# A graph network layer on one core: the one-hots of a dense group as one tensor_tensor over its eight tiles

## The chip, the core and the metric

The kernel runs on one core of a Trainium2 chip. Its time is the device time of one execution in microseconds (us): 1362.35 us, the median of 3 runs (1359.41 to 1364.01).

A core has engines that run side by side and meet at semaphores. TensorE (PE in the profile, its weight loads PEld) multiplies matrices into PSUM. VectorE (DVE) and ScalarE (ACT) work elementwise on SBUF and PSUM. GpSimd (POOL) does elementwise work too, and it issues the indirect DMAs here. SyncE (SP) issues most other transfers. Each engine takes its instructions in the order of the program.

## The reference

There are 6250 nodes with 64 features and 200000 edges, sorted by `dst`. What is computed, with its names:

```python
h = relu(layernorm(x))
row, col = src, dst                              # edge_index = stack([src, dst])
msg = concat([h[col], edge_attr], axis=1)        # 200000 x 128
msg = maximum(msg @ W1a + b1a, 0) @ W1b + b1b    # 200000 x 64
summed = segment_sum(msg, row)                   # into 6250 nodes, by src
agg = summed / maximum(counts, 1)[:, None]
out = maximum(concat([h, agg], axis=1) @ W2a + b2a, 0) @ W2b + b2b
result = x + out
```

The gather by `dst` is easy, since the edges are sorted by it. The sum by `src` is the hard part: each edge's row has to reach an arbitrary node.

## The kernel before, in words

**Preparation (to about 90 us).** The layer norm, the table of `h @ W1a`'s upper half, and for every edge of the dense part (960 columns of 128 edges, `DT`) the bucket of nodes that it belongs to and its rank there. From these comes `pos`, an f32 number per edge: the place among 384 (`BLOCKS * P`) at which the edge's row is to be put. In lines 1428 and 1430 `pos` is finished by two instructions: edges that don't fit get `FAR` (1024) added for each of their key, so that they match no place, and then `place` is added.

**The loop (some 127 cycles).** Edges come in two kinds of groups. 120 *dense* groups have 8 tiles of 128 edges (names with `d` or `DN`), 101 *sparse* groups have 6 tiles (`s` or `S`). A cycle handles a dense group `t`, in five of six cycles also a sparse group `s`, and sums the nodes of the dense group of 7 cycles before (`BEHIND`). For both kinds PE computes the first layer into `z_ps` and ScalarE applies the relu. Then the kinds differ.

- *Sparse group.* DVE builds a matrix that tells which edges of a tile have equal `src` (`same_src`, line 1218: one 16-bit tensor_tensor over six tiles), and splits the rows into bf16 parts (`split_rows`, line 1229). PE combines equal ones (line 1693), ScalarE copies the result to `vv` (line 976), DVE picks one edge of each set of equals and writes its index `sidx` (`pick_first`, lines 1247 and 1252). POOL then issues one indirect DMA per tile (line 744), which adds the rows of `vv` to a table in DRAM at the places in `sidx`: six *scatters* a sparse group. `vv` and `sidx` have four buffers (`VR`), so ScalarE may copy a group when the group four before it has been scattered (line 792 tells this). Four tables are used in turn, and a scatter waits until the one before it into the same table has landed.
- *Dense group.* DVE builds the one-hot matrix `oh1` of the places (`slots`, lines 1253 to 1262): for each of 8 tiles, 384 columns, 1 where the column's number equals the edge's place. PE multiplies with it (`route`, line 1704), which moves each row to its place; ScalarE copies the result (line 987), DMAs move it to a lane of its bucket, and 7 cycles later DVE builds one-hots of nodes (`locals_of`, line 1270, and `nodes`, line 1279), PE sums by them (line 1719), and DVE adds to `dense` (line 1287).

**The order.** It is written out by hand: each engine has a function `cycle` that calls the steps. On DVE a cycle runs: `nodes` (second half), `pick_first`, `hot` and `same_src` of the sparse group after next, `split_rows`, `hot` of the dense group after next, `split_dense` in two of five cycles (line 1240), `add_sums` of the first half, `slots` of the next dense group, `locals_of`, `nodes` (first half), `add_sums` of the second half. `oh1` has one buffer: `slots(t+1)` waits until `route(t)` is done, and `route(t+1)` waits for `slots_ready`, which the last of the eight instructions raises.

**The end (from about 1275 us).** The last seven cycles only sum nodes. Then the tables are added (on POOL, lines 884 and 886), divided by the counts, and the second layer is computed.

Of the kernel before, what the change touches and what calls it, by code (L numbers as in the profile page):

```python
# [6 lines left out]
P = 128  # L7
S, DN = 0, 1
# [3 lines left out]
TILES = (6, SIDES * SUB)  # L12
# [4 lines left out]
DENSE = MACROS * MACRO  # L17
SPARSE = -(-(N_EDGES - DENSE * GE[DN]) // GE[S])
DT = DENSE * TILES[DN]
# [9 lines left out]
BLOCKS = BUCKETS // SIDES  # L29
# [43 lines left out]
SPILL_AFTER = 13  # L73
OPEN = (SPARSE - LATE) * TILES[S] + SPILL
FAR = 1024.0
VECTOR = tuple(1 <= g <= MACRO or g % 5 in (1, 3) for g in range(DENSE + 1))
VECTOR_UP_TO = tuple(sum(VECTOR[:g]) for g in range(DENSE + 1))
FILLS = tuple(tuple(divmod(2 * f + i, BLOCKS) for i in range(2)) for f in range(SIDES * BLOCKS // 2))
# [28 lines left out]
def done(n):  # L107

    return n + START
# [80 lines left out]
def gnn_kernel(nc, x, e_t, e_rows, src_col, dst_col, src_row, dst_row, weights, row_biases, out):  # L190
    f32, i32, i16, bf16 = mybir.dt.float32, mybir.dt.int32, mybir.dt.int16, mybir.dt.bfloat16
    ALU, ACT, AX = mybir.AluOpType, mybir.ActivationFunctionType, mybir.AxisListType
# [3 lines left out]
    with ExitStack() as ctx:  # L196
        def sb(name, shape, dt=f32):
            return ctx.enter_context(nc.sbuf_tensor(name, shape, dt))
# [7 lines left out]
        def sems(names):  # L206
            return [sem(name) for name in names.split()]
# [25 lines left out]
        iota = sb("iota", [P, LOCAL], i16)  # L233
# [15 lines left out]
        oh1 = sb("oh1", [P, TILES[DN], BLOCKS * P], bf16)  # L249
# [4 lines left out]
        def words(first, n, parts=P):  # L254
            assert first + n <= AREA
            return area[0:parts, first:first + n]


        def loop_words(first, n):
            assert first + n <= LOOP  # L260
            return loop[:, first:first + n]
# [18 lines left out]
        place = loop_words(0, DT)  # L280
# [15 lines left out]
        key = words(0, DT)  # L296
# [12 lines left out]
        over = oh1_words[:, 2 * DT:3 * DT]  # L309
        assert DT >= LOCAL and 3 * DT <= TILES[DN] * BLOCKS * P  # L310
        pos = rank[:, 0:DT]
        digits = rank[:, DT:2 * DT].bitcast(bf16).rearrange("p (k g c) -> p k g c", k=TILES[DN], c=2)

        def stage_words(first, n):
# [84 lines left out]
        def rows3(kind, g):  # L399

            at = g.mod(MR) * TILES[DN] if kind == DN else 0
            return r3[kind][:, at:at + TILES[kind], :]

        def halves(kind, g):
# [36 lines left out]
        slots_ready, routing, routed_ready, local_ready, nodes_ready, summing, summed = sems(  # L441
            "slots_ready routing routed_ready local_ready nodes_ready summing summed")
# [13 lines left out]
        def on_vector(kind, g):  # L456

            return kind == S or VECTOR[g.base]

# [20 lines left out]
        def following(kind, g, n=1):  # L480

            return g.base + n < (DENSE if kind == DN else SPARSE)
# [12 lines left out]
        with nc.Block() as block:  # L495
# [568 lines left out]
            def _(dve):  # L1064
                steps = [0]

                def step(ins):

                    steps[0] += 1
                    ins.then_inc(dve_step, 1)  # L1070
                    dve.wait_ge(dve_step, steps[0])
# [104 lines left out]
                for b in range(BUCKETS):  # L1176
                    dve.wait_ge(ranks_raw, b + 1)
                    if b:
# [11 lines left out]
                                                    op0=ALU.mult, op1=ALU.add))  # L1190
# [52 lines left out]
                def pick_first(g):  # L1243

                    b, slot = g.mod(2), g.mod(VR)
                    dve.wait_ge(rows_ready, done(g.value(1)))
                    nc.vector.scalar_tensor_tensor(out=pick[:, b, :], in0=vv[:, slot, :, W], scalar=limit[:, 0:1],
                                                   in1=src_t[:, g.base * TILES[S]:(g.base + 1) * TILES[S]], op0=ALU.is_lt,
                                                   op1=ALU.mult).then_inc(pick_ready, 1)
                    dve.wait_ge(pick_ready, done(g.value(1)))  # L1250
                    dve.wait_ge(groups_ended, done(g.value(1 - VR)))
                    nc.vector.tensor_scalar(sidx[:, slot, :], pick[:, b, :], trash[:, 0:1], None, ALU.add).then_inc(sidx_ready, 1)

                def slots(t):

                    dve.wait_ge(routing, done(t.times(len(FILLS))))
                    if t.base == 0:
                        nc.vector.tensor_copy(rows3(DN, t)[:, :, DIG:DIG + 2],
                                              digits.rearrange("p k g c -> p k (g c)")[:, :, bass.ds(t.times(2), 2)])
                    for k in range(TILES[DN]):  # L1260
                        ins = nc.vector.tensor_scalar(oh1[:, k, :], iota[:, 0:BLOCKS * P], pos[:, bass.ds(t.value(k * DENSE), 1)], None, ALU.is_equal)  # L1261
                    ins.then_inc(slots_ready, 1)

                def locals_of(n):

# [8 lines left out]
                def nodes(n, h):  # L1274
                    dve.wait_ge(local_ready, done(n.value(1)))
                    units = units_of(PER * n.mod(MACRO) + h)
                    for g in range(MACRO):
                        at = h * MACRO + g
                        nc.vector.tensor_scalar(oh2[h][:, g, 0:units * P], iota[:, 0:units * P], local[:, n.mod(2), at:at + 1], None,  # L1279
                                                ALU.is_equal).then_inc(nodes_ready, 1)  # L1280
# [16 lines left out]
                def add_bias():  # L1297
                    dve.wait_ge(x_back, 16 * len(node_parts(x, 0, NTURNS)))
                    b2b = rowb[:, 1:2, :].to_broadcast([P, NT, D])
                    nc.vector.tensor_tensor(xs[:, 0:NT, :], xs[:, 0:NT, :], b2b, ALU.add).then_inc(xb_ready, 1)  # L1300
# [78 lines left out]
                def fast():  # L1379
                    spill_steps = {0: spill_decode, 1: spill_slots, 3: spill_edge, 7: spill_keys, 11: spill_split, 13: spill_first}  # L1380

                    def cycle(s, n, t, routes, sums_too):
                        if t.base == DENSE + 2:
                            add_bias()
                        if t.base in spill_steps:
                            spill_steps[t.base]()
                        now = t.plus(-BEHIND)
                        if sums_too:
                            nodes(now, 1)
                        if n and s.base:  # L1390
                            pick_first(s)
                        if n and following(S, s, 2):
                            hot(S, s.plus(2))
                            same_src(s.plus(2))
                        if n and following(S, s):
                            split_rows(s.plus(1))
                        if routes and following(DN, t, 2):
                            hot(DN, t.plus(2))
                        if routes and following(DN, t) and on_vector(DN, t.plus(1)):
                            split_dense(t.plus(1))  # L1400
                        if t.base == 9:
                            spill_same(0)
                        if t.base == 12:
                            spill_out()
                        if sums_too:
                            add_sums(now, 0)
                        if routes and following(DN, t):
                            slots(t.plus(1))
                        if -1 <= now.base < DENSE - 1:
                            locals_of(now.plus(1))  # L1410
                            nodes(now.plus(1), 0)
                        if t.base == 8:
                            spill_turned()
                        if t.base == 9:
                            spill_same(1)
                        if t.base == 10:
                            spill_relu()
                        if sums_too:
                            add_sums(now, 1)

                    hot(S, Count(0))
                    same_src(Count(0))
                    hot(DN, Count(0))
                    split_rows(Count(0))
                    hot(S, Count(1))
                    hot(DN, Count(1))
                    pick_first(Count(0))
                    step(nc.vector.scalar_tensor_tensor(out=pos, in0=key, scalar=FAR, in1=pos, op0=ALU.mult, op1=ALU.add))
                    dve.wait_ge(place_step, PLACED)
                    step(nc.vector.tensor_tensor(pos, pos, place, ALU.add))  # L1430
                    dve.wait_ge(lane_step, 13)
                    slots(Count(0))
                    same_src(Count(1))
                    for k in range(TABLES):
                        dve.wait_ge(scattered[k], 16)
                    cycles(cycle)
                    for m in range(MACRO):
                        add_early(m)
# [472 lines left out]
```

## Time and profile before

| | |
|---|---|
| median of 3 runs | 1362.35 us |
| the profiled execution | 1363.5 us, of which the span 1361.7 us |
| DVE busy | 1267.3 us, 93% |
| PE busy | 1221.0 us, 90% |
| POOL busy | 1075.7 us, 79% |
| ACT busy | 644.0 us, 47% |
| granted TensorE clock, mean | 0.964 of full |

The profile is of one execution. A row of a group gives the line, the engine, the operation, what it writes and reads, how often it ran (x), its busy time in us, the mean of one in ns, and after the bar the engine's idle time just before these instructions, with what ended it ("issue": nothing that the profile shows). In a timeline a row merges neighbours of one kind: start, time, line, count, and in brackets the idle time before it. Two instructions of one engine can overlap at their ends, so busy times of groups add up to a little more than the engine's.

### The profile page before, as it was taken

To read this page: it belongs to the slowest core of one execution; us is meant where nothing else is said; L and a number is where in the kernel's file an instruction comes from. 1 tells how busy PE (TensorE), PEld (TensorE's weight loads), DVE (VectorE), ACT (ScalarE), POOL (GpSimd) and SP (SyncE) were. 2 spreads that over 40 slices of the span, in tenths; PEclk is the share of its full clock that TensorE was granted. 3 is DMA by queue.
4 is the path that set the end of the run, shared out by engine and by line. 5 is a ranking of instruction groups with operands and counts; after the bars stand their busy time and mean duration, and the time that the engine had idled before them with its cause. 6 is when DMAs were issued, how large, how long until landed. Compare 5 with 4: busy or idle time off the path is not lost. (4 is left out here: it accounts for less than half of the span.)

```text
span 1361.7 us, 63658 instructions
## 1 busy us (share of the span) xinstructions
PE 1221.0 (90%) x26084; PEld 1164.2 (85%) x26084; DVE 1267.3 (93%) x3954; ACT 644.0 (47%) x1430; POOL 1075.7 (79%) x702
## 2 busy tenths in 40 slices
PE   4566799899999999998999999999998999999877
PEld 3455689898998989898998999899998999999765
DVE  7887799998999999999999999999998999999887
ACT  6324545454554545454454545454544545454205
POOL 3978888888888888888788878888788888888653
PEclk8779799999999999999999999999998999999989
DMA  5779898988999899898989989898998989997641
GB/s 146 280 186 222 175 186 177 202 164 169 198 187 204 179 194 183 181 199 164 214 166 193 192 185 205 174 207 173 204 184 155 206 180 201 179 213 142 171 128 49
DMA packets 243295, 249.00 MB, mean 183 GB/s; under 512 B 151959, under 2 KB 192664, under 8 KB 241848
## 3 DMA queue, kind: packets, MB, share of 16 engines
q1 hardware_dynamic: 141304, 181.65, 51.8%
q0 software_dynamic: 88256, 27.10, 24.9%
q10 hardware_dynamic: 13440, 36.14, 8.9%
q8 instruction: 207, 3.39, 1.0%
q14 instruction: 88, 0.72, 0.2%
HBM read 140.75 MB, written 31.76 MB: 127 GB/s over the span
## 5 line engine op out<-in xcount | busy, mean ns | idle before, releaser
L744 POOL DMA_INDIRECT sums<-vv,sidx x606 | 988.0, 1630 | 227.3 <-issue 163.8
L1719 PE MATMUL rank_ps<-area,loop 128*128 128x65 bf16 x17640 | 654.0, 194 | 10.4 <-DVE loop L1279 6.1
L1719 PEld LDWEIGHTS rank_ps<-area,loop 128*128 128x128 bf16 x17640 | 623.4, 98 | 18.0 <-DVE loop L1279 11.5
L1279 DVE TENSOR_SCALAR loop<-iota,local 128x512 bf16<-128x512 int16 (+1 forms) x1440 | 447.9, 377 | 4.2
L1704 PE MATMUL rank_ps<-r_d,oh 128*128 128x196 bf16 x2880 | 373.1, 252 | 43.1 <-issue 20.1
L1704 PEld LDWEIGHTS rank_ps<-r_d,oh 128*128 128x128 bf16 x2880 | 230.4, 98 | 72.2 <-issue 23.8
L1261 DVE TENSOR_SCALAR oh<-iota,rank 128x384 bf16<-128x384 int16 x960 | 267.0, 347 | 1.8 <-PE rank_ps L1704 1.8
L976 ACT ACTIVATE vv<-c_ps 128x396 f32<-128x396 f32 x101 | 50.5, 500 | 364.0 <-PE c_ps L1693 169.2
L987 ACT ACTIVATE loop<-rank_ps 128x392 bf16<-128x392 f32 x360 | 177.0, 496 | 51.9 <-PE rank_ps L1704 42.2
L987 ACT ACTIVATE staged<-rank_ps 128x392 bf16<-128x392 f32 x360 | 176.8, 498 | 42.3 <-PE rank_ps L1704 33.9
L965 ACT ACTIVATE r_d<-z_ps 128x512 f32<-128x512 f32 x258 | 154.3, 598 | 63.0 <-PE z_ps L1674 43.9
L1668 PE MATMUL z_ps<-wts,et_d 128*128 128x128 f32 x960 | 138.8, 288 | 4.8 <-DMA et_d<-in_e_t 2.1
L1287 DVE TENSOR_TENSOR dense<-rank_ps,dense 128x260 f32<-128x260 f32 x240 | 101.5, 423 | 27.0 <-PE rank_ps L1719 26.6
L1668 PEld LDWEIGHTS z_ps<-wts,et_d 128*128 128x128 f32 x960 | 118.6, 194 | 5.6 <-issue 4.6
L1229 DVE TENSOR_TENSOR r_s<-r_s 128x384 f32<-128x384 f32 x202 | 111.7, 553 | 3.8 <-ACT r_s L965 0.3
L1668 PE MATMUL z_ps<-wts,et_s 128*128 128x128 f32 x606 | 94.6, 294 | 0.0
L1668 PEld LDWEIGHTS z_ps<-wts,et_s 128*128 128x128 f32 x606 | 77.9, 196 | 0.0
L965 ACT ACTIVATE r_s<-z_ps 128x384 f32<-128x384 f32 x101 | 49.3, 488 | 54.3 <-PE z_ps L1674 53.2
L1693 PE MATMUL c_ps<-r_s,loop 128*128 128x64 bf16 (+1 forms) x1818 | 73.5, 194 | 1.0 <-issue 1.0
L1681 PE MATMUL z_ps<-r_d,minus_b 128*128 128x512 bf16 x138 | 55.6, 403 | 19.5 <-ACT r_d L965 19.4
L1240 DVE TENSOR_TENSOR r_d<-r_d 128x512 f32<-128x512 f32 x102 | 69.9, 685 | 1.8
L1210 DVE TENSOR_SCALAR hots_d<-ids_d,basew 128x1024 bf16<-128x1024 int16 x120 | 68.0, 567 | 3.1 <-DMA ids_d<-ids 3.1
(210 smaller groups left out, 881.2 us busy)
## 6 DMA issues: line engine op xcount, KB each, us to landing
ids_s<-ids SPq DMA_DIRECT2D x202, 192.0 KB
et_d<-in_e_t SPq DMA_DIRECT2D x120, 256.0 KB
ids_d<-ids SPq DMA_DIRECT2D x120, 256.0 KB
et_s<-in_e_t SPq DMA_DIRECT2D x101, 192.0 KB
area<-loop ACTq DMA_DIRECT2D x120, 147.0 KB
area<-loop SPq DMA_DIRECT2D x120, 147.0 KB
area<-staged SPq DMA_DIRECT2D x100, 147.0 KB
area<-staged ACTq DMA_DIRECT2D x80, 147.0 KB
```

What stands on the lines that cost most here:

```text
L744: nc.gpsimd.indirect_dma_start(out=sums[t][:, :], out_offset=bass.IndirectOffsetOnAxis(ap=index, axis=0), in_=rows, in_offset=None, comput ...
L965: nc.scalar.activation(rows3(kind, g)[:, :, PARTS[r]:PARTS[r] + D], z, ACT.Relu).then_inc(split_ready[kind], 1)
L987: nc.scalar.activation(staged[t.mod(2)][:, 2 * f:2 * f + 2, :], bank, ACT.Copy).then_inc(routed_ready, 1)
L1229: nc.vector.tensor_tensor(r3[S][:, :, PARTS[r + 1]:PARTS[r + 1] + D], r3[S][:, :, at:at + D], halves(S, g)[:, :, at:at + D], ALU.subtract) ...
L1240: nc.vector.tensor_tensor(rows[:, :, PARTS[r + 1]:PARTS[r + 1] + D], rows[:, :, at:at + D], halves(DN, g)[:, :, at:at + D], ALU.subtract). ...
L1261: ins = nc.vector.tensor_scalar(oh1[:, k, :], iota[:, 0:BLOCKS * P], pos[:, bass.ds(t.value(k * DENSE), 1)], None, ALU.is_equal)
L1279: nc.vector.tensor_scalar(oh2[h][:, g, 0:units * P], iota[:, 0:units * P], local[:, n.mod(2), at:at + 1], None, ALU.is_equal).then_inc(nod ...
L1287: nc.vector.tensor_tensor(part, l2_ps[h][:, 0:width], part, ALU.add).then_inc(summed, 1)
L1668: nc.tensor.matmul(z_ps[kind][:, j * P:(j + 1) * P], et[kind][:, slot, j * P:(j + 1) * P], wts[:, C_W1A_BOT:C_W1A_BOT + P], start=j == 0, ...
L1693: t = nc.tensor.matmul(c_ps[b][:, k * R:k * R + n], same[:, b, k, :], halves(S, g)[:, k, PARTS[r]:PARTS[r] + n], start=r == 0, stop=r == 2)
L1704: ins = nc.tensor.matmul(l1_ps[f % 2][:, i * RW:(i + 1) * RW], oh1[:, k, block * P:(block + 1) * P], halves(DN, t)[:, k, :], start=k == si ...
L1719: ins = nc.tensor.matmul(l2_ps[h][:, u * W:u * W + w], oh2[h][:, g % MACRO, u * P:(u + 1) * P], rows[:, PARTS[r]:PARTS[r] + w], start=g % ...
```

## The change

The eight tensor_scalar of `slots` become one tensor_tensor over all eight tiles: `iota` (the numbers 0 to 383, 16-bit) is read eight times, and the place of each edge is read over and over along a tile's 384 columns. For that `pos` is kept as 16-bit numbers, each twice in a row, in the room of the f32 number (`pos_pairs`), so that pairs of neighbouring columns are compared with a pair. The scalar read by the tensor_scalar was f32 and is gone. Ahead of the loop the two instructions that finish `pos` are written anew: the first one leaves `key * FAR + pos` in `key`; the second takes the smaller of that and 8192 (`NOWHERE`), adds `place`, and writes 960 x 2 numbers of 16 bit. The semaphore is raised by the one instruction.

```diff
+NOWHERE = 8192.0
...
         pos = rank[:, 0:DT]
+        pos_pairs = pos.bitcast(i16).rearrange("p (k g a) -> p k g a", k=TILES[DN], a=2)
...
-                    for k in range(TILES[DN]):
-                        ins = nc.vector.tensor_scalar(oh1[:, k, :], iota[:, 0:BLOCKS * P], pos[:, bass.ds(t.value(k * DENSE), 1)], None, ALU.is_equal)
-                    ins.then_inc(slots_ready, 1)
+                    shape = [P, TILES[DN], BLOCKS * P // 2, 2]
+                    nc.vector.tensor_tensor(oh1[:].rearrange("p k (h a) -> p k h a", a=2),
+                                            iota[:, 0:BLOCKS * P].rearrange("p (k h a) -> p k h a", k=1, a=2).to_broadcast(shape),
+                                            pos_pairs[:, :, t.base:t.base + 1, :].to_broadcast(shape), ALU.is_equal).then_inc(slots_ready, 1)
...
-                    step(nc.vector.scalar_tensor_tensor(out=pos, in0=key, scalar=FAR, in1=pos, op0=ALU.mult, op1=ALU.add))
+                    step(nc.vector.scalar_tensor_tensor(out=key, in0=key, scalar=FAR, in1=pos, op0=ALU.mult, op1=ALU.add))
                     dve.wait_ge(place_step, PLACED)
-                    step(nc.vector.tensor_tensor(pos, pos, place, ALU.add))
+                    step(nc.vector.scalar_tensor_tensor(out=pos.bitcast(i16).rearrange("p (c a) -> p c a", a=2),
+                                                        in0=key.rearrange("p (c a) -> p c a", a=1).to_broadcast([P, DT, 2]), scalar=NOWHERE,
+                                                        in1=place.rearrange("p (c a) -> p c a", a=1).to_broadcast([P, DT, 2]),
+                                                        op0=ALU.min, op1=ALU.add))
```

No step is put elsewhere. On DVE, in a cycle in the first part of the loop, the order stands so before (`oh` is the one-hot, `local` the numbers of nodes behind it, `dense` the sums):

```order
L1210 TENSOR_SCALAR hots_d<-ids_d,basew 128x1024
L1287 TENSOR_TENSOR dense<-rank_ps,dense 128x260
L1261 TENSOR_SCALAR oh<-iota,rank 128x384 x8
L1270 SCALAR_TENSOR_TENSOR local<-area 128x6x2
L1279 TENSOR_SCALAR loop<-iota,local 128x512 x6
```

and so in the changed kernel, whose lines are numbered two or three higher:

```order
L1212 TENSOR_SCALAR hots_d<-ids_d,basew 128x1024
L1290 TENSOR_TENSOR dense<-rank_ps,dense 128x260
L1263 TENSOR_TENSOR oh<-iota,rank 128x3072
L1273 SCALAR_TENSOR_TENSOR local<-area 128x6x2
L1282 TENSOR_SCALAR loop<-iota,local 128x512 x6
```

Eight instructions of 384 elements have become one of 3072, with the same neighbours.

## Rows read from the trace of the kernel before

**Rows 1.** The page's busy times: us (share of the span) xinstructions of each engine.

```profile
PE 1221.0 (90%) x26084; PEld 1164.2 (85%) x26084; DVE 1267.3 (93%) x3954; ACT 644.0 (47%) x1430; POOL 1075.7 (79%) x702
```

**Rows 2.** Two stretches: busy us (instructions) of PE, PEld, DVE, ACT, POOL; clock, DMA.

```profile
400.00:500.00 100.00, 96.08 (x2180) 93.22 (x2176) 98.11 (x313) 48.94 (x109) 82.69 (x52) 1.00 0.94 197
...
1000.00:1100.00 100.00, 94.47 (x2078) 91.66 (x2075) 94.16 (x304) 49.50 (x109) 81.74 (x51) 0.97 0.94 189
```

**Rows 3.** DVE's groups by line, 175 to 1250 us: the one-hots of places.

```profile
L1261 DVE TENSOR_SCALAR oh<-iota,rank 128x384 bf16<-128x384 int16 x867 | 242.3, 348 | 0.0
```

**Rows 4.** POOL's groups by line, 175 to 1250 us: the scatters.

```profile
L744 POOL DMA_INDIRECT sums<-vv,sidx x542 | 881.3, 1626 | 191.8 <-issue 146.7 <-DMA sums<-vv,sidx 40.8 <-DVE sidx L1252 4.0
```

**Rows 5.** Waits, 175 to 1250 us: total us, times, longest; ACT, DVE, POOL.

```profile
ACT vv L976 <- POOLq L792: 108.7, 19, 9.6
...
DVE dense L1287 <- PE rank_ps L1719: 23.8, 24, 2.8
DVE pick L1247 <- ACT vv L976: 1.5, 1, 1.5
...
POOL sums L744 <- DMA sums<-vv,sidx: 40.8, 58, 1.8
```

**Rows 6.** DVE's groups by line and form, the whole span.

```profile
L1261 DVE TENSOR_SCALAR oh<-iota,rank 128x384 bf16<-128x384 int16 x960 | 267.0, 347 | 1.8 <-PE rank_ps L1704 1.8
L1229 DVE TENSOR_TENSOR r_s<-r_s 128x384 f32<-128x384 f32 x202 | 111.7, 553 | 3.8 <-ACT r_s L965 0.3
...
L1240 DVE TENSOR_TENSOR r_d<-r_d 128x512 f32<-128x512 f32 x102 | 69.9, 685 | 1.8
...
L1218 DVE TENSOR_TENSOR loop<-ids_s,srcf 128x768 bf16<-128x768 int16 x101 | 55.4, 548 | 0.0
```

**Rows 7.** Timeline near 805 us, DVE and POOL: start, us, what.

```profile
804.29 2.29 DVE L1261 TENSOR_SCALAR oh<-iota,rank 128x384 bf16<-128x384 int16 x8
...
805.38 1.63 POOL L744 DMA_INDIRECT sums<-vv,sidx  x1 [0.30 <-issue]
```

**Rows 8.** Timeline near 820 us, DVE and POOL.

```profile
820.65 1.14 DVE L1229 TENSOR_TENSOR r_s<-r_s 128x384 f32<-128x384 f32 x2
...
820.65 1.96 POOL L744 DMA_INDIRECT sums<-vv,sidx  x1 [0.31 <-issue]
```

**Rows 9.** Timeline near 304 us, DVE and POOL.

```profile
304.16 0.55 DVE L1218 TENSOR_TENSOR loop<-ids_s,srcf 128x768 bf16<-128x768 int16 x1
304.63 1.14 DVE L1229 TENSOR_TENSOR r_s<-r_s 128x384 f32<-128x384 f32 x2
...
304.16 2.44 POOL L744 DMA_INDIRECT sums<-vv,sidx  x1 [0.90 <-DMA sums<-vv,sidx]
```

**Rows 10.** Timeline near 614 us, DVE and POOL.

```profile
613.49 1.40 DVE L1240 TENSOR_TENSOR r_d<-r_d 128x512 f32<-128x512 f32 x2
...
615.15 2.26 DVE L1261 TENSOR_SCALAR oh<-iota,rank 128x384 bf16<-128x384 int16 x8
617.33 0.17 DVE L1270 SCALAR_TENSOR_TENSOR local<-area 128x12 f32<-128x12 bf16 x1
...
614.13 1.55 POOL L744 DMA_INDIRECT sums<-vv,sidx  x1 [0.30 <-issue]
615.99 1.62 POOL L744 DMA_INDIRECT sums<-vv,sidx  x1 [0.30 <-issue]
```

**Rows 11.** Timeline ahead of the loop, DVE and POOL.

```profile
88.71 1.16 DVE L1430 TENSOR_TENSOR rank<-rank,loop 128x960 f32<-128x960 f32 x1
...
87.93 2.34 POOL L744 DMA_INDIRECT sums<-vv,sidx  x1 [5.38 <-DVE sidx L1252]
```

**Rows 12.** Timeline at the loop's end, POOL.

```profile
1305.57 1.55 POOL L744 DMA_INDIRECT sums<-vv,sidx  x1 [0.35 <-DMA sums<-vv,sidx]
1320.12 0.73 POOL L884 TENSOR_TENSOR area<-area 128x260 f32<-128x260 f32 x1 [13.01 <-DVE area L1594]
```

## The prediction, made before the changed kernel was run

> **What bounds the kernel now.** I read the page's busy shares first [rows 1]. VectorE (DVE) has 93% of the span, TensorE (PE) 90%, GpSimd (POOL) only 79%; by that row alone the change, which shortens DVE work, ought to pay. Two stretches of the loop [rows 2] say that DVE and PE are both at 94 to 98% there and that neither is clearly ahead. So I asked of each engine what it waits for, in the stretch from 175 to 1250 us, where 108 dense groups pass (867 one-hot instructions, eight a group [rows 3]).
>
> POOL gives the answer. Its only work there is one indirect DMA per tile of 128 edges, which adds rows to a table. In 1075 us it runs 542 of them, busy for 881.3 us, and idle for 191.8 [rows 4]; the two make 1073.1 of the 1075 us. Of the idle time 146.7 us is "issue", the 0.30 us between one scatter and the next [rows 7], and 40.8 us is waiting for earlier scatters to land. For DVE it waited 4.0 us in all. An engine whose every idle moment is its own is the one that sets the pace, whatever its busy share says. A scatter comes every 1.98 us (1075 / 542), six make a sparse group, and the other engines are held to that: ScalarE, which copies a sparse group's rows for POOL, waited 108.7 us for POOL to give a buffer back [rows 5]. DVE and PE are close behind, so DVE's own waits are small (23.8 us for PE, 1.5 us for those copies [rows 5]). But time saved on DVE alone can only lengthen its waits, as long as POOL gets no faster. The question is then what the change does to POOL.
>
> **What DVE does to a scatter.** A scatter takes 1.55 us when nothing disturbs it [rows 10] and 1.63 on average [rows 4]. The long ones can be set against what DVE ran just after they began. Around 820 us a scatter starts at 820.65, with the first of two tensor_tensor of line 1229 (both inputs in SBUF, 0.553 us each [rows 6]), and takes 1.96: 0.41 too much [rows 8]. The first tensor_tensor ends at 821.20, so the scatter asked for something at 820.65 + 0.55 - 0.41 = 0.14 us after its start and got it when DVE's instruction ended. At 304.16 it is the 16-bit tensor_tensor of line 1218, the very form that the change brings: the scatter takes 2.44, 0.89 too much, and 304.16 + 0.14 + 0.89 = 305.19 is the end of the next instruction, line 1229's first (304.63 + 0.55), which began 0.08 us before line 1218's ended [rows 9]. So a tensor_tensor with two SBUF inputs holds a scatter that asks during it until it ends, and through the next such one where that follows without a gap. A scatter that asks in the first moments is let by: the one of 614.13 asks at 614.27, 0.07 us into the second instruction of line 1240 (613.49 + 1.40 - 0.69 = 614.20), and takes 1.55 [rows 10].
>
> The eight tensor_scalar that are removed hardly hold it. The scatter of 805.38 starts inside their stretch (804.29 to 806.58) and takes 1.63, that of 615.99 likewise 1.62 [rows 7, 10]: 0.08 us, since a scatter gets in between two short instructions. The Trainium skill (SBUF — State Buffer, Who interferes with whom) states it more strictly: a tensor_scalar in a mode that uses both ports of the pair which DVE and GpSimd share blocks the other for the whole instruction. By that rule half of one instruction's 0.35 us [rows 6] would be lost per scatter already now, 0.17 in place of 0.08, and the sum below would come out some 12 us lower; the rows decide for 0.08.
>
> **The change part by part.**
> - Removed: eight tensor_scalar a group, 267.0 us for 960 [rows 6], 2.23 us a group.
> - Added: one tensor_tensor of 3072 elements. Lines 1229 and 1240, in f32, give 553 ns for 384 elements and 685 for 512 [rows 6]: 132 / 128 = 1.03 ns an element and 157 ns fixed. Line 1218, 16-bit with pairs as here, takes 548 for 768 [rows 6]: (548 - 157) / 768 = 0.51 an element, half. So 3072 elements take 157 + 3072 x 0.51 = 1.72 us at line 1218's rate, or 157 + 3072 x 1.03 = 3.32 at the f32 rate. I take 1.72, since types, pair layout and operation are those of line 1218. The next instruction can start 0.08 us before the end, so DVE gives up 1.64 for 2.23 us: 0.59 x 120 groups = 71 us less DVE work. None of it is on the path that sets the end; POOL is its cover. PE gets its one-hots at most 0.6 us earlier a group and waits later, for ScalarE, which waits for POOL.
> - What it costs POOL: a scatter is held if it asks between about 0.1 us after the instruction's start and its end, a stretch of 1.62 us. Scatters ask every 1.98 us, so 0.82 of the groups have one, and on average it waits half the stretch, 0.81: 0.66 us a group. The instruction behind it (line 1270, 0.17 us, both inputs in SBUF) begins 0.08 before its end [rows 10] and may hold the scatter on, as line 1229 did behind line 1218: 0.09, counted for half of the 0.82, 0.04. That is 0.70 us a group, 84 us for 120. What falls away: 2.2 us of tensor_scalar had 2.2 / 1.98 = 1.1 scatters a group at 0.08, some 10 us. Net +74.
> - What comes back: of the 40.8 us of waiting for landings (58 times) the issue's 0.30 each would be there anyway, which leaves 23 us. A scatter that comes later finds more landed; I take back 15, between 0 and 23.
> - Once, ahead of the loop: the add of line 1430 (1.16 us for 960 elements [rows 11]) becomes one instruction that writes 1920 elements, 157 + 1920 x 1.03 = 2.13 us, +1.0. The first scatter already lies beside these instructions and takes 2.34 us [rows 11]; it may be held a little longer. From 87.93 us on POOL is the path, so I count 1 us, between 0 and 2.
> - The loop's end: POOL's last scatter starts at 1305.57 us, and its next work waits 13.01 us, for DVE's line 1594 [rows 12]. The sums' drain on DVE and PE moves with the last sparse group, and I count nothing here, between 0 and 10.
>
> Sum: 74 - 15 + 1 = +60 us on the profiled execution's 1363.5 us (span 1361.7), 1423.5. That run lies 1.15 over the median of 1362.35, so the forecast is 1422 us.
>
> The bounds of the hold are far apart. Below: no scatter is held, and the 10 us of now go as well, 1363.5 - 10 = 1353. Above: each group holds a scatter for its whole length and the next instruction's, (1.72 + 0.09) x 120 - 10 = +207, 1570. Between them the value depends on where in the instruction the scatters ask. POOL and DVE are tied to each other (ScalarE waits for POOL, DVE for ScalarE), so the places need not be spread evenly; at 0.4 us a group the net is 48 - 10 - 15 + 1 = +24, 1387, at 1.1 it is 132 - 10 - 15 + 1 = +108, 1471.
>
> **The rivals.**
> - POOL slips by the new instruction (faster). Where scatters ask within its first 0.1 us or outside it, as at 614.13 [rows 10], none is held. Then only the 10 us go: 1353. It decides if the hold is under 0.08 us a group. For it: the ties could settle so. Against it: the instruction is 1.72 us long and an undisturbed scatter repeats in 1.85, so nearly every group has one asking inside. Partly so, the two cancel: the hold would have to lie near 0.1 to 0.2 us a group, and the time within 0.3%.
> - DVE is the bound after all (faster). Its share is the largest [rows 1], and it does not wait for POOL's buffers directly [rows 5]. Then 71 us come off until PE is full; PE is busy 94 to 96 of 100 us [rows 2], so some 4% of about 1140 us of loop, 45 us: 1318. Against it: POOL had 4.0 us of waiting for DVE in 1075 [rows 4].
> - The new form does not run at line 1218's rate (much slower). At 3.32 us DVE has 1.09 us more a group, and every group holds a scatter, on average for 3.2 - 1.98 / 2 = 2.2 us: 264 - 10 = +254, 1617. Against it: line 1218 [rows 6]; its first input is not broadcast, which is the one difference.
>
> **How the numbers follow.** The forecast, POOL held for 0.4 to 1.1 us a group, has 0.72, with a range of its own from 1387 to 1471. A weaker hold, 0.2 to 0.4 us, 1368 to 1387, has 0.08; a cancelling one 0.05; POOL slipping by 0.06; DVE as the bound 0.06; the slow form or a longer hold 0.03. A change under 0.3%, 4 us, can't be told from none here. Slower: 0.72 + 0.08 + 0.03 = 0.83; the same 0.05; faster 0.12. The range that leaves out both faster cases, the cancelling one and the longest hold is 1368 to 1471, 0.80.
>
> **What would show it.** Right: the new tensor_tensor (line 1263 there) near 1.72 us, 120 times; scatters of up to 3.3 us, each begun shortly before or in one of these and ending 1.4 us after it or after the end of line 1270's instruction behind it; their mean up from 1.63 by 0.1 or more (74 / 606 = 0.12); POOL without waits for others still; DVE's busy time down by some 70 us and its idle time up by more than 100, before the pick (waiting for ScalarE's copies); ScalarE's wait for POOL's buffers longer. Wrong: scatters that stay at 1.55 to 1.63 while the new instruction runs, or POOL waiting for DVE's indices for tens of microseconds; in the second case DVE or PE was the bound.

## The result, and the profile after

The changed kernel takes 1423.36 us, the median of 10 runs (1417.89 to 1429.85); the kernel before 1363.95 us in as many (1359.41 to 1376.38). The ratio is 1.0419, with a 95% interval from 1.0382 to 1.0455. The profiled execution took 1416.99 us, of which the span 1415.2 us: 6 us under that median, so some of the difference is not seen in its trace.

The page's busy times, us (share of the span) xinstructions, as in [rows 1]:

```profile
PE 1237.8 (87%) x26084; PEld 1180.7 (83%) x26084; DVE 1228.2 (87%) x3114; ACT 637.8 (45%) x1430; POOL 1139.7 (81%) x702
```

DVE does 39 us less, and the kernel is 54 us longer. POOL is busy for 64 us more. PE is busy for 17 us more with the same instructions; the mean granted clock of the span is 0.948 in place of 0.964 of full speed. But PE's idle time, the span less the busy time, grows too, from 141 to 177 us, so a slower PE is not what made the kernel longer. The same two stretches of the loop as in [rows 2], in the same columns (PE, PEld, DVE, ACT, POOL):

```profile
400.00:500.00 100.00, 95.39 (x2151) 92.68 (x2150) 91.27 (x235) 50.26 (x111) 80.69 (x49) 0.98 0.91 178
1000.00:1100.00 100.00, 94.40 (x2057) 90.41 (x2053) 89.08 (x231) 46.21 (x105) 84.10 (x49) 0.97 0.89 178
```

In these stretches PE is nearly as full as before and at nearly the same granted clock; DVE now idles 9 to 11 us of 100 where it idled 2 to 6. POOL runs 49 instructions in 100 us in place of 52 and 51.

The scatters' group over the whole span, in the kernel before and then in the changed one (busy us, mean ns, idle before):

```profile
L744 POOL DMA_INDIRECT sums<-vv,sidx x606 | 988.0, 1630 | 227.3 <-issue 163.8
```

```profile
L746 POOL DMA_INDIRECT sums<-vv,sidx x606 | 1049.3, 1732 | 217.6 <-issue 167.7
```

606 scatters take 61.3 us more, and the idle time before them is 9.7 us less: +51.6 us, which is nearly the whole of the difference of the spans, 53.5. The last scatter starts at 1359.79 us, 54.2 later than in [rows 12], and what follows is as it was:

```profile
1359.79 1.55 POOL L746 DMA_INDIRECT sums<-vv,sidx  x1 [0.31 <-DMA sums<-vv,sidx]
1374.16 0.73 POOL L886 TENSOR_TENSOR area<-area 128x260 f32<-128x260 f32 x1 [12.82 <-DVE area L1600]
```

The new instruction and what it does are seen in the timeline around 760 us, DVE and then POOL (start, us, what, idle before):

```profile
760.16 1.75 DVE L1263 TENSOR_TENSOR oh<-iota,rank 128x3072 bf16<-128x3072 int16 x1
761.82 0.18 DVE L1273 SCALAR_TENSOR_TENSOR local<-area 128x12 f32<-128x12 bf16 x1
...
774.97 1.75 DVE L1263 TENSOR_TENSOR oh<-iota,rank 128x3072 bf16<-128x3072 int16 x1
```

```profile
761.20 2.13 POOL L746 DMA_INDIRECT sums<-vv,sidx  x1 [0.30 <-issue]
...
774.76 1.55 POOL L746 DMA_INDIRECT sums<-vv,sidx  x1 [0.30 <-issue]
776.62 1.55 POOL L746 DMA_INDIRECT sums<-vv,sidx  x1 [0.31 <-issue]
```

The scatter of 761.20 asks about 0.13 us after its start, at 761.33, and takes 0.58 too long, so it goes on at 761.91, where DVE's instruction ends (760.16 + 1.75). Fifteen microseconds later the scatter of 774.76 asks at 774.89, just before the next such instruction starts, and takes its 1.55.

The waits from 175 to 1250 us (total us, times, longest) answer to [rows 5]:

```profile
ACT vv L978 <- POOLq L794: 201.1, 31, 10.2
```

```profile
DVE dense L1290 <- PE rank_ps L1725: 69.8, 51, 4.2
DVE pick L1249 <- ACT vv L978: 32.4, 20, 3.3
```

```profile
POOL sums L746 <- issue: 145.8, 476, 0.6
POOL sums L746 <- DMA sums<-vv,sidx: 31.3, 45, 1.8
POOL sums L746 <- DVE sidx L1254: 0.3, 1, 0.3
```

ScalarE waits 201 us for POOL's buffers where it waited 109; DVE waits 46 us more for PE's sums and 31 more for ScalarE's copies; POOL waits 0.3 us for DVE, where it waited 4.0.

### The profile page after: what moved, and what is told of

Its sections match the earlier page's. It is cut to its first block and busy times, and to the rows that moved or that the text cites. A ratio compares the mean times of both kernels' runs of the same rounds, so it can differ in the third digit from the quotient of the medians.

```text
span 1415.2 us, 62818 instructions
## 1 busy us (share of the span) xinstructions
PE 1237.8 (87%) x26084; PEld 1180.7 (83%) x26084; DVE 1228.2 (87%) x3114; ACT 637.8 (45%) x1430; POOL 1139.7 (81%) x702
## 3 DMA queue, kind: packets, MB, share of 16 engines
q0 software_dynamic: 88256, 27.10, 24.5%
## 5 line engine op out<-in xcount | busy, mean ns | idle before, releaser
L746 POOL DMA_INDIRECT sums<-vv,sidx x606 | 1049.3, 1732 | 217.6 <-issue 167.7
L1725 PE MATMUL rank_ps<-area,loop 128*128 128x65 bf16 x17640 | 665.5, 195 | 10.8 <-DVE loop L1282 6.3
L1725 PEld LDWEIGHTS rank_ps<-area,loop 128*128 128x128 bf16 x17640 | 637.3, 99 | 16.0 <-DVE loop L1282 8.3
L1282 DVE TENSOR_SCALAR loop<-iota,local 128x512 bf16<-128x512 int16 (+1 forms) x1440 | 456.4, 383 | 4.3
L1710 PE MATMUL rank_ps<-r_d,oh 128*128 128x196 bf16 x2880 | 385.6, 258 | 47.6 <-ACT staged L989 21.8
L1710 PEld LDWEIGHTS rank_ps<-r_d,oh 128*128 128x128 bf16 x2880 | 236.2, 100 | 79.1 <-ACT staged L989 27.2
L1263 DVE TENSOR_TENSOR oh<-iota,rank 128x3072 bf16<-128x3072 int16 x120 | 209.8, 1749 | 1.8 <-PE rank_ps L1710 1.7
L1212 DVE TENSOR_SCALAR hots_d<-ids_d,basew 128x1024 bf16<-128x1024 int16 x120 | 72.4, 604 | 1.6 <-DMA ids_d<-ids 1.6
```

The lines of the kernel that those rows point to most:

```text
L746: nc.gpsimd.indirect_dma_start(out=sums[t][:, :], out_offset=bass.IndirectOffsetOnAxis(ap=index, axis=0), in_=rows, in_offset=None, comput ...
L1212: ins = nc.vector.tensor_scalar(hots[kind][:, g.mod(2), part], dst[:, part], basew[:, window_of(kind, g, k):window_of(kind, g, k) + 1], No ...
L1263: nc.vector.tensor_tensor(oh1[:].rearrange("p k (h a) -> p k h a", a=2), iota[:, 0:BLOCKS * P].rearrange("p (k h a) -> p k h a", k=1, a=2) ...
L1710: ins = nc.tensor.matmul(l1_ps[f % 2][:, i * RW:(i + 1) * RW], oh1[:, k, block * P:(block + 1) * P], halves(DN, t)[:, k, :], start=k == si ...
L1725: ins = nc.tensor.matmul(l2_ps[h][:, u * W:u * W + w], oh2[h][:, g % MACRO, u * P:(u + 1) * P], rows[:, PARTS[r]:PARTS[r] + w], start=g % ...
```

## The experiments

The theory is the prediction's: GpSimd's stream of scatters paces the loop, and a DVE instruction with two SBUF inputs holds a scatter that asks while it runs until it ends. The rivals are that the length or lateness of the one instruction costs, whatever its inputs, and that POOL isn't the pace. The kernel before took 1358.11 us beside the first four kernels and 1357.08 beside the last four; ratios are to these.

### Two sources for the same long instruction

In the kernel before, one tensor_tensor in place of the eight tensor_scalar compares with the f32 places as they are. Both inputs are in SBUF:

```diff
-                    for k in range(TILES[DN]):
-                        ins = nc.vector.tensor_scalar(oh1[:, k, :], iota[:, 0:BLOCKS * P], pos[:, ...], None, ALU.is_equal)
-                    ins.then_inc(slots_ready, 1)
+                    nc.vector.tensor_tensor(oh1[:], iota[:, 0:BLOCKS * P].rearrange("p (k e) -> p k e", k=1).to_broadcast(shape),
+                                            pos.rearrange("p (k g) -> p k g", k=TILES[DN])[:, :, t.base:t.base + 1].to_broadcast(shape),
+                                            ALU.is_equal).then_inc(slots_ready, 1)
```

> The kernel before, with one tensor_tensor for the one-hots over the eight tiles, but with the f32 places as they are in SBUF: both inputs in SBUF, and at the f32 rate about 3.3 us long. Theory (hold): GpSimd paces the loop, and each scatter that asks while the instruction runs is held to its end; every group holds one, 2.2 us on average, so POOL loses some 250 us and the time is near 1600 us (1560 to 1640). Rival (length): only the longer VectorE work counts, +1.0 us x 120, and scatters stay near 1.63 us: about 1475 us.

In the second kernel the group's eight places are first copied to PSUM, to columns that nothing else uses:

```diff
+                    dve.wait_ge(routed_ready, done(t.times(len(FILLS), -1)))
+                    near_pos = l1_ps[0][:, 2 * RW:2 * RW + TILES[DN]].rearrange("p (k g) -> p k g", g=1)
+                    step(nc.vector.tensor_copy(near_pos, pos.rearrange("p (k g) -> p k g", k=TILES[DN])[:, :, t.base:t.base + 1]))
...
+                                            near_pos.to_broadcast(shape), ALU.is_equal).then_inc(slots_ready, 1)
```

> The same instruction of the same length, but the eight places of the group are first copied to a free stretch of PSUM (one small copy and a wait, 0.2 to 0.3 us), so that only one input lies in SBUF. Theory (hold): no scatter is held by it, scatters in its stretch take 1.55 us, and VectorE (about 10.9 us a group in place of 9.6) becomes the bound: 1450 to 1500 us, 100 us or more under the run with places in SBUF. Rival (length, or any long tensor_tensor disturbs GpSimd): within 20 us of the run with places in SBUF, scatters slowed alike.

Measured: 1620.63 us (ratio 1.1935, 1.1897 to 1.1973) with the places in SBUF, inside the range that the theory gave, and 1507.0 (1.1112, 1.1059 to 1.1166) with them in PSUM. The instruction itself is equally long in both (DVE's groups by form, first from SBUF, then from PSUM):

```profile
L1261 DVE TENSOR_TENSOR oh<-iota,rank 128x3072 bf16<-128x3072 int16 x120 | 401.9, 3349 | 2.1 <-PE rank_ps L1705 1.8
```

```profile
L1264 DVE TENSOR_TENSOR oh<-iota,rank_ps 128x3072 bf16<-128x3072 int16 x120 | 402.4, 3354 | 4.1
```

But the scatters differ. A timeline of the kernel with SBUF places, DVE and POOL:

```profile
701.78 3.35 DVE L1261 TENSOR_TENSOR oh<-iota,rank 128x3072 bf16<-128x3072 int16 x1
```

```profile
702.63 3.93 POOL L744 DMA_INDIRECT sums<-vv,sidx  x1 [0.30 <-issue]
```

and of the kernel with PSUM places:

```profile
705.59 3.35 DVE L1264 TENSOR_TENSOR oh<-iota,rank_ps 128x3072 bf16<-128x3072 int16 x1
```

```profile
706.23 1.55 POOL L744 DMA_INDIRECT sums<-vv,sidx  x1 [0.30 <-issue]
708.09 1.55 POOL L744 DMA_INDIRECT sums<-vv,sidx  x1 [0.30 <-issue]
```

In the first a scatter that asks at 702.76 is held for 2.38 us, to 705.14, the instruction's end at 705.13. In the second two scatters begin and ask inside the instruction, and both take 1.55. Over the whole traces, counted as in the table further below, 127 scatters asked inside the SBUF instruction and were held for 293 us together; 195 asked inside the PSUM one and were held for 0.3. From 175 to 1250 us POOL's group reads, SBUF first:

```profile
L744 POOL DMA_INDIRECT sums<-vv,sidx x444 | 933.3, 2102 | 135.4 <-issue 131.4 <-DMA sums<-vv,sidx 4.0
```

```profile
L744 POOL DMA_INDIRECT sums<-vv,sidx x484 | 776.6, 1605 | 296.0 <-DVE sidx L1252 155.2 <-issue 130.7 <-DMA sums<-vv,sidx 10.0
```

With places in PSUM POOL waits 155 us for DVE's indices: DVE, slowed by more than 1 us a group, is the bound there, at 7 us over the range that was expected. So it is not the length that holds a scatter, it is the second input in SBUF. The Trainium skill (SBUF — State Buffer, Who interferes with whom) says so: an instruction of DVE with two SBUF inputs, whose second comes through the read port shared with GpSimd, is in the way of a GpSimd instruction that reads SBUF. These two kernels agree, with 2102 against 1605 ns a scatter.

### The same one-hots in shorter pieces

Both kernels here are the changed one with its one instruction cut up. Eight 16-bit tensor_tensor of one tile, nothing between them:

```diff
+                    for k in range(TILES[DN]):
+                        ins = nc.vector.tensor_tensor(oh1[:, k:k + 1, :]..., iota..., pos_pairs[:, k:k + 1, t.base:t.base + 1, :].to_broadcast(shape), ALU.is_equal)
+                    ins.then_inc(slots_ready, 1)
```

> The changed kernel with eight tensor_tensor of one tile each (16-bit pairs, both inputs in SBUF, about 0.35 us) in place of the one of 3072 elements. Theory (hold, and a scatter is held through the next instruction where that follows at once): the eight hold like one of 2.3 us, 1.2 us a group, about 1480 us. Theory (hold, but a scatter gets in between two instructions): at most 0.35 us a scatter, 0.15 on average, about 1375 us. Rival (what costs is the one long instruction, by order or lateness of the one-hots): as before, 1364 us.

Two of four tiles, the second waiting for the first:

```diff
+                    for k in (0, TILES[DN] // 2):
+                        ins = nc.vector.tensor_tensor(oh1[:, k:k + TILES[DN] // 2, :]..., ALU.is_equal)
+                        if k == 0:
+                            step(ins)
+                    ins.then_inc(slots_ready, 1)
```

> The changed kernel with two tensor_tensor of four tiles, the second waiting for the first (0.94 us each, a gap of some 0.03 us). Theory (hold): a scatter gets in at the gap, so each half holds on its own, 2 x 0.84 x 0.84 / (2 x 1.98) = 0.36 us a group against 0.66: about 1390 us (1380 to 1400). Rival (the stretch as a whole counts): 1423 us as the changed kernel, or more for the added 0.1 us.

Measured: 1380.37 us (ratio 1.0148, 1.0106 to 1.019) with eight, 1380.21 (1.0146, 1.011 to 1.0182) with two. Both lie between the kernel before and the changed one. So the length of the stretch as a whole doesn't decide. The two pieces came out at the lower end of what was expected: they held scatters for 42 us in all, 0.35 us a group where 0.36 was reckoned, and none beyond the end of a piece. Eight pieces, each less than half as long, gained nothing on two. They held scatters for 40 us, some 0.3 us for each that asked, where 0.15 was expected. A scatter mostly gets in between two of the eight, but not always. This one of that kernel, DVE's pieces and POOL, did not:

```profile
307.89 2.23 DVE L1264 TENSOR_TENSOR oh<-iota,rank 128x384 bf16<-128x384 int16 x8
```

```profile
308.97 2.60 POOL L746 DMA_INDIRECT sums<-vv,sidx  x1 [0.30 <-issue]
```

It asks at 309.10 and goes on 1.05 us later, at 310.15, when the eighth piece has ended (310.12). Counted over the trace, some 130 scatters asked inside one of the pieces, and some 30 were held beyond the end of the one that ran. When they asked tells most of these apart: of the 29 that asked 0.10 to 0.15 us after a piece began, 21 were held on, and of the 64 that asked 0.15 to 0.20 us after it, one. Why was not found.

### Fewer scatters

In both kernels each sparse group scatters five of its six tiles; the rows of the sixth are not added, so the sums lack them. The heart of the edit, the same in both (four other lines count the scatters and follow it):

```diff
-                    for k in range(TILES[S]):
+                    for k in range(SCATTERED):          # TILES[S] - 1
```

> The kernel before, with the last of the six scatters of each sparse group left out (its rows are not added). Theory (GpSimd paces the loop): POOL's stream shortens by 101 x 1.98 us, VectorE at 9.62 us a group becomes the bound: 1325 to 1345 us, and POOL waits for others for tens of us. Rival (VectorE is the bound before already): within 5 us of 1364.

> The changed kernel with the same scatters left out. Theory (GpSimd paces the loop, and the change's gain on VectorE is real but hidden): with POOL out of the way the change pays, 10 to 30 us under the kernel before with the same scatters left out: 1305 to 1330 us. Rival (the change is slow for another reason than the scatters): 40 to 60 us over the kernel before with the same scatters left out.

Measured: 1331.69 us (ratio 0.9817, 0.9775 to 0.986) for the kernel before with five scatters, 1301.34 (0.9607, 0.9564 to 0.965) for the changed one with five. The order is turned round: here the change gains 30 us, 2.3%, the upper end of the 10 to 30 that were expected, and its time lies 4 us under the range given for it. POOL's waits from 175 to 1250 us show what gave way, first in the kernel before:

```profile
POOL sums L745 <- DVE sidx L1253: 160.8, 47, 8.9
```

and in the changed one:

```profile
POOL sums L747 <- DVE sidx L1255: 48.1, 19, 4.7
```

POOL now waits for DVE's indices, so it no longer sets the pace, and a shorter DVE pays, though the scatters are still held. Not DVE alone is the bound then: from 175 to 1250 us DVE and PE are both busy for 97% in the first kernel, and DVE for 97 and PE for 99% in the second; these runs don't part the two. What the change takes from DVE was there all along; with six scatters a group it had nowhere to go.

### One hold less

Lines 1229 and those around it hold scatters already in the kernel before. The first of the two splits can read max(z, 0) from PSUM, where z still stands, in place of its copy in SBUF:

```diff
-                        nc.vector.tensor_tensor(r3[S][:, :, PARTS[r + 1]:PARTS[r + 1] + D], r3[S][:, :, at:at + D],
-                                                halves(S, g)[:, :, at:at + D], ALU.subtract).then_inc(parts_ready, 1)
+                        part, half = r3[S][:, :, PARTS[r + 1]:PARTS[r + 1] + D], halves(S, g)[:, :, at:at + D]
+                        if r:
+                            ins = nc.vector.tensor_tensor(part, r3[S][:, :, at:at + D], half, ALU.subtract)
+                        else:
+                            z = z_ps[S][:, 0:TILES[S] * D].rearrange("p (t d) -> p t d", d=D)
+                            ins = nc.vector.scalar_tensor_tensor(out=part, in0=z, scalar=0.0, in1=half, op0=ALU.max, op1=ALU.subtract)
+                        ins.then_inc(parts_ready, 1)
```

> The kernel before, with the first of the two split instructions of a sparse group (f32 tensor_tensor, both inputs in SBUF) reading its first input from PSUM, as max(z, 0) there: one input in SBUF. Theory (hold): that half holds no scatter; of the 26 us of holds at the splits and the tensor_tensor ahead of them in the trace of before half goes: 1348 to 1357 us. Rival (POOL meets another instruction in its place, or it isn't the bound): 1360 to 1366 us.

> The changed kernel with the same edit to the split. Theory (hold): the hold of the one-hots stays, that of the first split goes: 1405 to 1416 us. Rival: 1420 to 1426 us.

Measured: on the kernel before 1341.44 us (ratio 0.9887, 0.9853 to 0.9922), the best of all kernels here with the whole work; on the changed one 1405.33 (1.0347, 1.0298 to 1.0395), under the changed kernel's 1.0419, with intervals that overlap. In the first, DVE's groups by form show that the edit costs it nothing (553 ns in [rows 6]):

```profile
L1234 DVE SCALAR_TENSOR_TENSOR r_s<-z_ps,r_s 128x384 f32<-128x384 f32 x101 | 55.3, 548 | 0.3 <-ACT r_s L965 0.3
```

and POOL's group from 175 to 1250 us, beside [rows 4], that the scatters are shorter and that POOL still paces:

```profile
L744 POOL DMA_INDIRECT sums<-vv,sidx x554 | 885.6, 1599 | 187.9 <-issue 151.9 <-DMA sums<-vv,sidx 30.1 <-DVE sidx L1257 4.4
```

The time lies under the 1348 to 1357 us that were expected, which started from the 1364 of the kernel before; in these runs that kernel took 1357.08. Beside it the gain is 16 us, where half of 26 us of hold was expected to go. The hold at lines 1218 and 1229 fell by more than half, from 26.2 us to about 8 (counted as in the table below); the remaining split no longer stands right behind another such instruction, which may be why. All 606 scatters together took 17.5 us less. On the changed kernel the time is at the lower end of what was expected, but not for the reason given. The hold at the splits fell from 24.5 to about 6 us, while that at the one-hots grew from 77.9 to some 98, and the scatters together took 6 us more. The idle time before them shrank by 16, as the waits for landings went from 43.4 to 21.6 (the whole span):

```profile
L746 POOL DMA_INDIRECT sums<-vv,sidx x606 | 1055.1, 1741 | 201.6 <-issue 172.9 <-DMA sums<-vv,sidx 21.6 <-DVE sidx L1259 6.2
```

There the scatters met another instruction instead, and the gain is not shown to come from the hold.

## Why the prediction was right, and where its steps were off

For each scatter, the table takes what it lasted over 1.547 us and puts it down to the DVE instruction that ran 0.125 us after its start. Sums over the whole span, in us:

| DVE instruction at that moment | before | after |
|---|---|---|
| one-hots of places (1261; 1263 after) | 9.1 | 77.9 |
| splits (1229; 1231) | 20.2 | 24.5 |
| equal sources (1218; 1220) | 6.0 | 1.3 |
| one-hots of nodes (1279; 1282) | 8.1 | 2.2 |
| all scatters | 50.6 | 112.2 |

- *POOL paces the loop.* Right, and shown by the runs with five scatters: the change slows the kernel with six and speeds it up with five.
- *A scatter is held to the end of an instruction with two SBUF inputs.* Right: the 0.58 us of 761.20 above, and the pair of kernels with places in SBUF and in PSUM.
- *Length of the instruction.* 1.72 us forecast, 1749 ns measured:

```profile
L1263 DVE TENSOR_TENSOR oh<-iota,rank 128x3072 bf16<-128x3072 int16 x120 | 209.8, 1749 | 1.8 <-PE rank_ps L1710 1.7
```

- *Hold of a group.* 0.66 us forecast for the instruction itself, 77.9 / 120 = 0.65 measured. Both factors came out: 98 scatters were held, 0.82 a group, for 0.80 us on average, where 0.82 and 0.81 were forecast. But the step behind the second factor, that they ask evenly over the instruction, missed. Of the 106 that asked while it ran, 39 asked 0.8 to 1.0 us after its start, where an even spread has some 12. That this crowd lies near the middle, so that the mean wait is still half the stretch, is luck: the prediction gave no reason for it.
- *Hold through the next instruction*, 0.04 us a group. This term missed: the scatter of 761.20 goes on at 761.91, though line 1273's instruction began at 761.82 and ended at 762.00. None of the 98 went on later than 0.02 us after the end of line 1263. The term made 5 us of the 84. Behind line 1218 a scatter was held on to the end of line 1229's first in 7 of 9 holds of the kernel before, behind line 1263 never; the runs don't say why.
- *What falls away*, 10 us: 9.1. Net +74 forecast, 68.8 measured. The 0.08 us of a scatter is no property of the short tensor_scalar, though. In the kernel before, 132 scatters asked inside one and 119 were held, 118 of them to within 0.02 us of its end. It cost little because 112 asked 0.20 to 0.25 us after the start of an instruction of 0.35; of the 12 that asked earlier, 10 were not held.
- *What comes back at the landings*, 15 us: the idle time before scatters fell by 9.7.
- *Ahead of the loop*, +1 us: the instruction takes 2.16 us as reckoned (2.13), but the first scatter is held no longer than before, 2.34 us in both, and starts 0.18 us later:

```profile
88.90 2.16 DVE L1433 SCALAR_TENSOR_TENSOR rank<-area,loop 128x1920 int16<-128x1920 f32 x1
```

```profile
88.11 2.34 POOL L746 DMA_INDIRECT sums<-vv,sidx  x1 [5.38 <-DVE sidx L1254]
```

- *Not in the sum:* the holds at the other instructions change too. The nodes' and the equal sources' holds lost 10.6 us, the splits' gained 4.3; that scatters held at the one-hots come to these at other moments is the likely reason, not a shown one. With these, 61.6 us of longer scatters and -9.7 of idle time stand where the sum had 74 and -15: errors of 12 and 5 us with opposite signs, so +60 was forecast, +51.9 is found on POOL in the profiled execution, and +59 between the medians of 10 runs, of which the profiled pair shows 53.5. That the forecast of 1422 and the median of 1423.36 are so close is in part luck.
- *DVE's saving*, 71 us, was over-sized as busy time: 267.0 - 209.8 = 57 us at the one-hots, and the engine's total fell by only 39. The two figures of 2.23 and 1.64 us were of different kinds, the first a busy time in which overlaps count once, the second a step from start to start. The nodes' one-hots also took 6 ns longer each (381 in place of 375). Nothing in the forecast hung on it, only the price of the rival that DVE is the bound.
- *Where DVE idles.* Expected before the pick; most came before the sums instead, 69.8 us from 23.8, as PE delivers them later: its own waits for ScalarE grew from 23.8 to 64.9 us from 175 to 1250 us. Over the span DVE's idle time grew by 93 us, a little short of the 100 that were named as a sign.
- *The lower bound of the range.* The sum at 0.2 us a group is 24 - 10 - 15 + 1 = 0, so 1363.5 and not 1368, which belongs to 0.24. Nothing that was measured hangs on it.

Of the rivals, POOL slipping by the instruction happens for single scatters (774.76) but not as a rule, DVE as the bound is refuted by the runs with five scatters, and the slow form by the 1749 ns.

## What to carry to other kernels

An engine with 79% of busy time can be the one that paces: ask which engine waits only for itself, and take a change's gain from that engine. Before putting two SBUF inputs into one long VectorE instruction, look whether GpSimd issues indirect DMAs beside it, and what its instructions last when they start during an instruction of that form; a shorter piece, or one input in PSUM, keeps the hold small. (The 16-bit form with its places in PSUM was not run here.) In this kernel the same rule, turned on an instruction that was there already, gave 1.1%. And look where the requests fall within the instruction: on both forms of the one-hots they crowd at one moment, so that half the instruction's length is only a guess at what is lost.

## What the runs showed of the hardware that was not expected

- Eight 16-bit tensor_tensor of 384 elements keep DVE busy as long as eight tensor_scalar of 384: 267.4 us for 960 against 267.0 [rows 6]. What one instruction over eight tiles saves comes from having one in place of eight, and the operation takes no part in it:

```profile
L1264 DVE TENSOR_TENSOR oh<-iota,rank 128x384 bf16<-128x384 int16 x960 | 267.4, 348 | 1.9 <-PE rank_ps L1712 1.8
```

- Eight tensor_scalar of 384 elements hold a scatter to the end of the one that runs and no further (118 of 119 holds). Eight tensor_tensor of the same size mostly do the same, but hold it beyond that end in a quarter of the cases.
- A scatter that asks in the first moments of an instruction is let by. At line 1263 the four that asked 0.09 to 0.13 us after its start were not held; the two that asked at 0.18 and 0.20 were, for 1.6 us.
